# A transformer layer on one core: a new order of each engine's program, and two banks for the first two x2 turns

**Profiler page.** How to read it: one execution, slowest core, us unless ns; L and a number is a source line. 1 busy time by engine, 2 the same in 40 slices (tenths; PEclk the granted TensorE clock), 3 DMA queues, 4 the chain that set the end, 5 groups by cost and what they waited for, 6 DMA issues and landing times.

```text
span 252.2 us, 6895 instructions
## 1 busy us (share of the span) xinstructions
PE 234.6 (93%) x2203; PEld 217.3 (86%) x2203; DVE 186.8 (74%) x468; ACT 171.0 (68%) x471; POOL 116.0 (46%) x208
## 2 busy tenths in 40 slices
PE   6887776999799999999999999999999999999995
PEld 2665555999799998999999999999899999998995
DVE  6588877578977778778786888778877877675352
ACT  4789778876677768676957776776867695652231
POOL 0455976149661647146434536163714651243240
PEclk9799995899999999999999999999999999999999
DMA  6894442000001000100010000000010001000101
GB/s 188 291 406 145 122 132 83 0 3 1 3 1 44 0 3 1 42 0 0 0 42 0 0 0 27 14 0 0 0 42 0 0 0 45 0 3 0 42 3 42
DMA packets 6400, 10.86 MB, mean 43 GB/s; under 512 B 1136, under 2 KB 2032, under 8 KB 6256
## 3 DMA queue, kind: packets, MB, share of 16 engines
q1 hardware_dynamic: 5952, 10.32, 11.6%
q10 hardware_dynamic: 432, 0.34, 0.6%
HBM read 8.55 MB, written 2.10 MB: 42 GB/s over the span
## 4 chain that ended last, share of the span: by engine, by line
PE 59%; ACT 17%; DVE 12%; issue 9%; DMA 2%; ACTq 1%; DVEq 0%
PE mlp_ps L659 13%; PE mlp_ps L661 12%; PE mlp_ps L660 12%; ACT probs L472 7%; PE half_ps L729 5%; DVE raw_max L965 3%; PE half_ps L720 2%; DVE h_lo L929 2%; DVE minus_max L968 2%; PE half_ps L738 2%; PE mlp_ps L774 2%; DMA lnw_sb<-in_ln_w_dram 2%; ACT m_hi L517 2%; ACT wgu_sb L512 1%; ACT q_st L466 1%
## 5 line engine op out<-in xcount | busy, mean ns | idle before, releaser
L659 PE MATMUL mlp_ps<-h_hi,wgu_hi 128*128 (+1 forms) x256 | 76.3, 298 | 0.0
L660 PE MATMUL mlp_ps<-h_lo,wgu_hi 128*128 (+1 forms) x256 | 72.3, 282 | 0.0
L661 PE MATMUL mlp_ps<-h_hi,wgu_lo 128*128 (+1 forms) x256 | 72.2, 282 | 0.0
L472 ACT ACTIVATE probs<-half_ps,minus_max,unscale 128x128 f32<-128x128 f32 x120 | 45.2, 466 | 21.9 <-DVE minus_max L968 21.9
L339 POOL TENSOR_TENSOR m_lo<-wgu_sb,m_hi 128x512 fp32r<-128x512 f32 x31 | 40.0, 1289 | 42.7 <-ACT m_hi L517 42.7
L659 PEld LDWEIGHTS mlp_ps<-h_hi,wgu_hi 128*128 128x128 f32 x256 | 48.4, 189 | 1.4
L660 PEld LDWEIGHTS mlp_ps<-h_lo,wgu_hi 128*128 128x128 f32 x256 | 48.6, 190 | 0.0
L661 PEld LDWEIGHTS mlp_ps<-h_hi,wgu_lo 128*128 128x128 f32 x256 | 48.5, 189 | 0.0
L1034 DVE SCALAR_TENSOR_TENSOR wgu_sb<-wgu_sb,mlp_ps 128x512 f32<-128x512 f32 x32 | 22.0, 687 | 34.5 <-ACT wgu_sb L512 34.5
L659 PE MATMUL mlp_ps<-wd_hi,m_hi 128*128 128x256 f32 x128 | 38.0, 297 | 0.0
L660 PE MATMUL mlp_ps<-wd_lo,m_hi 128*128 128x256 f32 x128 | 35.9, 281 | 0.0
(11 more groups left out here) (154 smaller groups left out, 541.5 us busy)
## 6 DMA issues: line engine op xcount, KB each, us to landing
wgu_sb<-in_wgu_dram SPq DMA_DIRECT2D x2, 1024.0 KB, 7.3
xT_sb<-in_xT_dram SPq DMA_DIRECT2D x7, 256.0 KB, 3.0
x_sb<-in_x_dram SPq DMA_DIRECT2D x7, 256.0 KB, 3.1
out_dram<-x_sb SPq DMA_DIRECT2D x7, 256.0 KB, 2.0
wd_sb<-in_wd_dram SPq DMA_DIRECT2D x1, 1024.0 KB, 10.5
tw_sb<-in_tw_dram SPq DMA_DIRECT2D x2, 256.0 KB, 3.6
wqkv_sb<-in_wqkv_dram ACTq DMA_DIRECT2D x1, 320.0 KB, 3.5
x_sb<-in_x_dram SPq DMA_DIRECT2D x2, 128.0 KB, 3.4
```

The lines of the kernel that those rows point to most:

```text
L472: e = nc.scalar.activation(probs[:, h], head_bank(t, i)[:, (h % HH) * S:(h % HH + 1) * S], ACT.Exp, bias=minus_max[:, h:h + 1], scale=unsc ...
L659: nc.tensor.matmul(out_ap, a_hi, b_hi, start=first, stop=False)
L660: nc.tensor.matmul(out_ap, a_hi, b_lo, start=False, stop=False)
L661: return nc.tensor.matmul(out_ap, a_lo, b_hi, start=False, stop=last)
```

**Old kernel.**

| | before |
|---|---|
| median of the runs | 256.02 us |
| the profiled execution: own time, span | 253.96 us, 252.2 us |
| busy in the span: TensorE, VectorE, ScalarE, GpSimd | 234.6, 186.8, 171.0, 116.0 us |
| 0 to 60 us: TensorE busy, granted clock | 48.27 us, 0.91 |
| 20 to 36 us: ScalarE busy, TensorE busy | 13.96 us, 12.73 us |
| 230 to 252 us: TensorE busy | 19.53 us |

**Computes.**

```python
def ada_rms(x, t, w, tw):                     # t: (16, 256), one row for each sequence
    n = x * rsqrt(mean(square(x), -1) + 1e-6)
    return n * (w * (1.0 + t @ tw.T))[:, None, :]

h = ada_rms(x, cond, ln1_w, ln1_tw)
q, k, v = h @ Wq.T, h @ Wk.T, h @ Wv.T        # 8 heads of q, 1 of k and v, 32 wide
q, k = rope(q, pos), rope(k, pos)
attn = softmax(q @ k.T / sqrt(32))            # within a sequence, no mask
x = x + (attn @ v) @ Wo.T                     # "x2" in the kernel
h = ada_rms(x, cond, ln2_w, ln2_tw)
return x + (silu(h @ Wg.T) * (h @ Wu.T)) @ Wd.T     # 1024 wide inside
```

**Modification.**

`schedule`, `part` and the table `PIECES` go away. Each of the four compute engines gets a list of calls written out for the prologue and the first group, for the loop body over groups 2 to 6, and for the last group with its MLP. The functions called stay the same but for these: the turn of x2 of sequence 1 uses bank 2 of the MLP's banks and no longer waits for the low part of sequence 0's; the fillers read a zeroed float16 tile of their own (`warm`), two matmuls of 256 columns for one of 512; the first scale product (`ada_scale(0)`) no longer waits for the load of the norm weights, which has a semaphore of its own; and the last subtraction of VectorE becomes the function `last_low`. The core of the diff, with TensorE's list in full ahead of the first group and the loop body:

```diff
-SPARE = dict(before_ada=7, before_qkv=6, ...)
-PIECES = (((0, 0, 0, 1, 1, 2, 2, 3), (0, 2, 1, 1, 1, 1, 1, 4)), ((1, 1, 1, 1, 0, 2, 2, 5), (0, 2, 1, 1, 1, 1, 1, 4)),
-          ((1, 1, 1, 1, 0, 2, 2, 5), (0, 2, 3, 0, 2, 0, 5, 0)))
+SPARE = dict(before_ada=9, before_qkv=4, ...)
...
+        def x2_bank(t):
+            return mlp_ps[:, 2 if second(t) else 3, 0]
...
             def v_unscales():
+                pool.wait_ge(unscale_done, 1)
...
-                    hi = nc.scalar.activation(h2_hi[:, pick(t), c], mlp_ps[:, 3, 0, c * S:(c + 1) * S].unsqueeze(1), ACT.Copy,
+                    hi = nc.scalar.activation(h2_hi[:, pick(t), c], x2_bank(t)[:, c * S:(c + 1) * S].unsqueeze(1), ACT.Copy,
...
+            def warm_pair():
+                for half in range(2):
+                    nc.tensor.matmul(mlp_bank[1][:, half * TOK:(half + 1) * TOK], warm[:, 0:P], warm[:], start=True, stop=True)
             def keep_warm(n):
                 for _ in range(n):
-                    nc.tensor.matmul(mlp_bank[1], wqkv_hi[:, 0, 0:P],
-                                     wqkv_hi[:].rearrange("p c n -> p (c n)")[:, 0:2 * TOK], start=True, stop=True)
+                    warm_pair()
...
                 if isinstance(t, int) and t < 2:
                     wait(pe, ctx_done, 4)
-                    wait(pe, h2_lo_done, t)
...
-                pe.wait_ge(*((ld_tw2, 16) if n else (ld_cond, 48)))
+                pe.wait_ge(*((ld_tw2, 16) if n else (ld_cond, 32)))
...
             project_qkv(0, 0)
+            ada_scale(1)
             project_qkv(1, 1)
-            ada_scale(1)
+            keep_warm(5)
+            turn_qk(0)
             keep_warm(4)
-            turn_qk(0)
-            keep_warm(5)
             scores(0)
+            turn_qk(1)
             project_qkv(2, 0)
-            turn_qk(1)
+            scores(1)
+            keep_warm(2)
             turn_probs(0, 0)
             keep_warm(4)
-            scores(1)
             turn_probs(0, 1)
-            keep_warm(5)
+            keep_warm(7)
+            turn_probs(1, 0)
             context(0, 0)
+            keep_warm(1)
             context(0, 1)
-            turn_probs(1, 0)
+            keep_warm(1)
             turn_probs(1, 1)
-            keep_warm(4)
+            turn_context(0, True)
+            keep_warm(2)
             context(1, 0)
-            turn_context(0, True)
+            keep_warm(1)
             context(1, 1)
+            keep_warm(3)
             project_out(0, True)
             turn_context(1, True)
             project_out(1, True)
             turn_qk(2)
+            keep_warm(4)
+            scores(2)
             turn_x2(0, 0, None)
-            keep_warm(2)
-            scores(2)
             project_qkv(3, 1)
-            keep_warm(2)
             turn_x2(1, 1, None)
-            schedule(pe, part)
+            keep_warm(4)
+            turn_probs(2, 0)
+            mlp_piece(0, 0, True)
+            mlp_piece(0, 1, True)
+            turn_probs(2, 1)
...
+            with pe.Fori(2, G - 1) as g:
+                turn_probs(2 * g, 0)
+                mlp_piece(g - 2, 20, True)
+                turn_probs(2 * g, 1)
+                turn_x2(2 * g - 1, 1, NPAIR * (g - 2 + 1))
+                mlp_piece(g - 2, 21, True)
+                mlp_piece(g - 2, 22, True)
+                mlp_piece(g - 2, 23, True)
+                context(2 * g, 0)
+                mlp_piece(g - 1, 0, True)
+                turn_qk(2 * g + 1)
+                context(2 * g, 1)
+                mlp_piece(g - 1, 1, True)
+                mlp_piece(g - 1, 2, True)
+                mlp_piece(g - 1, 3, True)
+                turn_context(2 * g, True)
+                scores(2 * g + 1)
+                mlp_piece(g - 1, 4, True)
+                mlp_piece(g - 1, 5, True)
+                project_out(2 * g, True)
+                project_qkv(2 * g + 2, 0)
+                turn_probs(2 * g + 1, 0)
+                mlp_piece(g - 1, 6, True)
+                mlp_piece(g - 1, 7, True)
+                turn_probs(2 * g + 1, 1)
+                mlp_piece(g - 1, 8, True)
...
```

More of the change, by code:

```diff
@@ new lines, in _ @@
+            split_v(3)
+            rstd1_of(5, 1)
+            weight_low(range(9, 10))
+            rope_sum(4)
+            rstd2_of(2, 0)
+            qk_low(4)
+            low_of_pair(0, 0)
+            low_of_pair(0, 1)
+            weight_low(range(10, 11))
+            low_of_pair(0, 2)
+            split_v(4)
+            weight_low(range(11, 12))
+            rstd2_of(3, 1)
+            low_of_pair(0, 3)
+            rope_sum(5)
+            with pool.Fori(2, G - 1) as g:
+                qk_low(2 * g + 1)
+                rstd1_of(2 * g + 2, 0)
+                split_v(2 * g + 1)
+                rstd2_of(2 * g, 0)
+                rope_sum(2 * g + 2)
+                qk_low(2 * g + 2)
+                low_of_pair(g - 1, 0)
+                split_v(2 * g + 2)
+                low_of_pair(g - 1, 1)
+                low_of_pair(g - 1, 2)
+                rstd1_of(2 * g + 3, 1)
+                rstd2_of(2 * g + 1, 1)
+                low_of_pair(g - 1, 3)
+                rope_sum(2 * g + 3)
@@ L415, in _ @@
+            qk_low(15)
+            split_v(15)
+            low_of_pair(6, 0)
+            rstd2_of(14, 0)
+            low_of_pair(6, 1)
+            low_of_pair(6, 2)
+            rstd2_of(15, 1)
+            low_of_pair(6, 3)
+            low_of_pair(7, 0)
+            low_of_pair(7, 1)
+            low_of_pair(7, 2)
         @block.scalar
@@ new lines, in _ @@
+            k_out(3)
+            q_out(3)
+            c_high(2)
+            square1(5, 1, 2)
+            high_of_pair(0, 0)
+            weight_high(W_SCALAR[5:6])
+            exps(3, 0)
+            tanh_of_pair(0, 1)
+            qkv_out(4, 0)
+            exps(3, 1)
+            square2(2, 0)
+            p_high(3, 0)
+            p_high(3, 1)
+            qk_high(4)
+            tanh_of_pair(0, 2)
+            norm2_high(2)
+            high_of_pair(0, 1)
+            weight_high(W_SCALAR[6:7])
@@ new lines, in _ @@
+            k_out(4)
+            q_out(4)
+            weight_high(W_SCALAR[7:8])
+            norm1_high(5, 1, 2)
+            c_high(3)
+            high_of_pair(0, 2)
+            tanh_of_pair(0, 3)
+            exps(4, 0)
+            square2(3, 1)
+            exps(4, 1)
+            high_of_pair(0, 3)
+            qkv_out(5, 1)
+            with act.Fori(2, G - 1) as g:
+                norm1_high(2 * g + 2, 0, g + 1)
+                p_high(2 * g, 0)
+                p_high(2 * g, 1)
+                norm2_high(2 * g - 1)
+                qk_high(2 * g + 1)
+                k_out(2 * g + 1)
+                square1(2 * g + 2, 0, g + 1)
+                q_out(2 * g + 1)
+                tanh_of_pair(g - 1, 0)
+                c_high(2 * g)
+                norm1_high(2 * g + 3, 1, g + 1)
+                exps(2 * g + 1, 0)
+                exps(2 * g + 1, 1)
+                p_high(2 * g + 1, 0)
+                square2(2 * g, 0)
+                qkv_out(2 * g + 2, 0)
+                tanh_of_pair(g - 1, 1)
+                p_high(2 * g + 1, 1)
+                qk_high(2 * g + 2)
+                high_of_pair(g - 1, 0)
+                tanh_of_pair(g - 1, 2)
+                norm2_high(2 * g)
+                k_out(2 * g + 2)
+                q_out(2 * g + 2)
+                high_of_pair(g - 1, 1)
+                c_high(2 * g + 1)
+                square1(2 * g + 3, 1, g + 1)
+                high_of_pair(g - 1, 2)
+                tanh_of_pair(g - 1, 3)
+                exps(2 * g + 2, 0)
+                square2(2 * g + 1, 1)
+                qkv_out(2 * g + 3, 1)
+                exps(2 * g + 2, 1)
+                high_of_pair(g - 1, 3)
@@ new lines, in _ @@
+            p_high(14, 0)
+            norm2_high(13)
+            p_high(14, 1)
+            qk_high(15)
+            k_out(15)
+            q_out(15)
+            c_high(14)
+            tanh_of_pair(6, 0)
+            exps(15, 0)
+            exps(15, 1)
+            tanh_of_pair(6, 1)
+            high_of_pair(6, 0)
+            square2(14, 0)
+            p_high(15, 0)
+            p_high(15, 1)
+            tanh_of_pair(6, 2)
+            norm2_high(14)
+            high_of_pair(6, 1)
+            c_high(15)
@@ L655, in _ @@
+            high_of_pair(6, 2)
+            tanh_of_pair(6, 3)
+            square2(15, 1)
+            high_of_pair(6, 3)
+            norm2_high(15)
+            tanh_of_pair(7, 0)
+            high_of_pair(7, 0)
+            tanh_of_pair(7, 1)
+            tanh_of_pair(7, 2)
+            high_of_pair(7, 1)
+            high_of_pair(7, 2)
+            tanh_of_pair(7, 3)
+            high_of_pair(7, 3)
         @block.tensor
@@ new lines, in _ @@
+            context(2, 1)
+            mlp_piece(0, 4, True)
+            turn_qk(3)
+            mlp_piece(0, 5, True)
+            turn_context(2, True)
+            mlp_piece(0, 6, True)
+            scores(3)
+            project_qkv(4, 0)
```

(237 more changed lines are left out.)

287 lines of the change are left out of this document (59 added, 228 removed).

**Outcome.** Run time went down by 2.6%.

The median falls from 255.84 us (254.08 to 256.75, 4 runs) to 248.87 us (248.39 to 249.39, 4 runs). The ratio of the times is 0.9736, with a 95% interval of 0.968 to 0.9792, so the change makes the kernel 7.0 us faster.

The account below looks back on a forecast made before the run. TensorE was taken as the limit in the loop, with movable idle time ahead of it. Gains of 2.4 + 2.6 + 0.9 + 2 + 0.5 = 8.4 us, from 256.0 us, gave 247.6 us (242.5 to 254.0).

Parts of the forecast that it names:

- The shared bank: Ahead of the loop: the turn of sequence 1's x2 loses its 2.41 us wait with a bank of its own; 2.4 us.
- The clock: From 39.17 to about 45.4 us, at about half speed: no gap and four pairs of fillers give about 2.6 us.
- The fillers ahead of the first projection: At 8.18 us, six fillers hold the first projection up; four instead of six give about 0.9 us.
- Scores and exponentials issued earlier: First 60 us: these and row maxima issued earlier recover some 2 us of the other 9.3 us of TensorE idle time.
- The loop: Five rounds with TensorE work unchanged: at most some 1.4 us of idle time to give back, 0.5 us gain counted.
- The last group: Last group and tail: taken as already dense, so nothing was counted there.

**Why the prediction was right in its time, and where its reasons were wrong.**

The time was forecast as 247.6 us (242.5 to 254.0) and came out at 248.87 us. The direction and the place, ahead of the loop, were right. Of the five terms of the sum, the largest two, for the shared bank and for the clock, were not there in their size, and most of the gain has a cause that the sum did not name.

**Main cause.** The gain is made ahead of the loop: with the new prologue and first group, and the old loop and last group behind them, the kernel took 250.23 us against 255.67 us, 5.4 of the 7.0 us. There the first group's MLP starts earlier, and ScalarE's and VectorE's programs are reordered with it. From the first output projection to the loop it takes 34.26 us instead of 38.30 us, 4.04 of the 5.57 us by which the last MLP product came earlier, and the first MLP product comes 10.75 us after the first output projection instead of 14.49 us. Before, TensorE first did all turns and contexts of sequence 2, waiting between them, and then began on the MLP; after, MLP pieces fill those waits. The first tanh of ScalarE follows at once. ScalarE's timelines, first before, then after:

```profile
50.67 0.60 ACT L512 ACTIVATE wgu_sb<-mlp_ps 128x512 f32<-128x512 f32 x1
```
```profile
43.73 0.60 ACT L516 ACTIVATE wgu_sb<-mlp_ps 128x512 f32<-128x512 f32 x1 [0.17 <-PE mlp_ps L719]
```

It runs 6.9 us earlier, because its MLP pieces are done earlier and the weight copies that stood ahead of it in one block are spread out: the last product it needs started at 48.53 us before and at 43.41 us after, 5.1 us of the 6.9, and the rest is ScalarE's own order. Moving the pieces alone is not enough: with MLP pieces moved forward in the old kernel and ScalarE left as it was, the first product came at 41.62 us, but the first tanh only at 53.02 us; TensorE then waited 2.47 us for a free bank and nothing was gained (ratio 1.0032, 0.9997 to 1.0068), nor with the two banks added (1.0047, 1.0 to 1.0094). With the pieces moved back in the new kernel all of the gain was lost (256.13 against 248.87 us), but there the clock fell to 0.50 as well, so that run does not part the order from the clock. No run has ScalarE's and VectorE's new order behind TensorE's old one with the clock held, so how the gain divides between them stays open.

**The shared bank (2.4 us forecast).** This step was wrong. The 2.41 us wait of sequence 1's x2 turn was the longest single wait of TensorE, but it hid another: the turn of the probabilities behind it needs exponentials that end little earlier. With banks of their own in the old kernel, that turn waited 1.43 us and the time stayed (ratio 0.9999, 0.9957 to 1.004). With one bank put back into the new kernel the time stayed too (249.02 against 248.87 us); TensorE waited 1.83 us for the bank, but the first MLP product, which needs VectorE's low part of the second turn, came 10.74 us after the first output projection for 10.75 us with two banks. VectorE was busy with row maxima and their scaling in between, and set that time either way: it was busy 4.06 of the 4.10 us from 35.7 to 39.8 us. What would end the next wait was never asked.

**The clock (2.6 us forecast).** The fall is real; before, the granted clock read 0.50 from 40 to 44 us (columns as in the earlier trace rows):

```profile
40.00:44.00 4.00, 3.09 (x29) 2.35 (x28) 2.79 (x9) 2.88 (x10) 3.35 (x6) 0.50 0.02 7
```

With it gone, the granted clock from 36 to 46 us rose from 0.66 to 1.00. The term was too large. With fillers alone in the old kernel's gap, the clock stood at 1.00 in that stretch and the time fell by 1.5 us, not clear of noise (ratio 0.997, 0.993 to 1.001); in the profiled execution the stretch from the first output projection to the loop was 0.45 us shorter. Most of the slow stretch was not TensorE's to shorten: its turns ended earlier, and it waited 1.19 us for VectorE. In the new kernel without two groups of fillers the clock read 0.62 from 40 to 44 us in the traced execution, the longest of four (250.56 us), and the median was 248.15 us all the same. The Trainium skill says on the page TensorE: Matmul & The Clock Gate, in the section on the clock gate, that the throttled state is the default and that activity releases it. The traces agree so far: the granted clock fell to 0.50 behind the 2.41 us of idle time, and read 1.00 where fillers ran through it.

**The fillers ahead of the first projection (0.9 us forecast).** The first projection came 1.17 us earlier (9.17 for 10.34 us), but only 0.60 us was left at the first output projection. This opening shifts by itself: in another execution with the same new prologue, the first output projection came at 31.18 us, so 0.60 us can't be told from that shift.

**Scores and exponentials issued earlier (2 us forecast).** This is the term that stands nearest to the main cause, and it was too small and named the wrong work: what fills the waits is the MLP, not the attention.

**The loop (0.5 us gain forecast).** It is bound by TensorE, as said, but the sign was wrong: its five rounds took 136.82 us for 136.32 us. The wait for exponentials, 0.26 us a round, is gone; the time came back in other places. It is not that transposes and MLP products alternate more finely: MLP products come in 12 stretches a round, for 14 before, and ten of them in either kernel have their successor after about 0.20 us instead of 0.12 us. In the new round two starts come late:

```profile
122.50 0.38 PE L717 MATMUL mlp_ps<-h_hi,wgu_hi 128*128 x1 [0.15 <-issue]
...
138.96 0.44 PE L812 MATMUL bank_a<-ident_sb,ctx_n 128*128 128x128 f32 x2
```

The MLP product starts 0.34 us behind the last matmul of a context (0.03 us before), and the turn of the context 0.43 us behind the last MLP product (0.12 us before); both come back in the later rounds. They outweigh the wait that is gone, but no run took them away.

**The last group (nothing forecast).** It gained 1.43 us (44.96 to 43.53 us). TensorE's idle time of 0.6 us went; the other 0.8 us lie in its busy time, and no run shows where. The step that failed is the reading of a dense stage as a finished one. The new loop and last group paid only behind the new prologue and first group: behind the old ones the loop grew by 1.45 us and the median stayed at 255.76 us.

That the sum of 8.4 us came near the 7.0 us of the medians was luck: terms that were not there made up for terms that were missing. The profiled executions differ by 5.6 us only. The other 1.4 us are not in these two traces, but the old order's executions differ more among each other. In four of six traces with the old prologue the first output projection came at 29.62 to 29.67 us, the execution of before among them, and in the other two at 30.87 and 31.12 us. In one of these, of 257.01 us (old order, banks alone), the stretch from there to the loop took 40.07 us for 38.30 us besides, and the granted clock read 0.50 from 44 to 48 us and 0.71 from 48 to 52 us. That this is the rest was not tested.

**What to carry to other kernels.**

Before a wait is counted as gain, ask what ends next on the same engine: here a 2.41 us wait for a bank stood in front of a wait for exponentials, and removing it alone gave nothing. When work is moved forward on one engine to fill waits, move its consumers on the other engines too: MLP pieces moved on TensorE alone came back as a 2.47 us wait, since the tanh stood behind weight copies on ScalarE. Compare traces by marks that both kernels have, since the opening of a run can shift all later times by 2 us.

**What the runs showed of the hardware that was not expected.**

A small operation of VectorE can last as long as a large one of GpSimd that runs beside it. In the new prologue the normalisation of x2 (L1180) took 0.35 us for one sequence and 1.43 us for the next, which began within 0.02 us of GpSimd's subtraction of a weight and ended 0.14 us behind it. VectorE's and GpSimd's timelines of the kernel after:

```profile
32.97 0.35 DVE L1180 TENSOR_SCALAR x2n<-x_sb,rstd 128x256 f32<-128x256 f32 x1 [0.27 <-POOL rstd L325]
...
35.58 1.43 DVE L1180 TENSOR_SCALAR x2n<-x_sb,rstd 128x256 f32<-128x256 f32 x1
```
```profile
35.60 1.27 POOL L339 TENSOR_TENSOR wgu_lo<-wgu_sb,wgu_hi 128x512 fp32r<-128x512 f32 x1
```

The 1.08 us more are most of the 1.24 us for which the turn of x2 still waits. The scaling of the row maxima (L1139), ahead of the low part of x2 on which the first MLP product waits, is stretched in the same way, to 1.05 us from 0.32 us for the one before it:

```profile
38.16 1.05 DVE L1139 TENSOR_SCALAR minus_max<-raw_max,unscale 128x4 f32<-128x4 f32 x1
```
```profile
37.91 1.28 POOL L339 TENSOR_TENSOR wgu_lo<-wgu_sb,wgu_hi 128x512 fp32r<-128x512 f32 x1
```

Not every operation of VectorE is: two that read the MLP's banks (L1205, L1212) took 0.68 and 0.69 us from 44.91 us on, inside two GpSimd subtractions from 43.85 to 46.38 us, and 0.69 us each from 230.35 us on with none beside them. In the last group the new order moved a normalisation and a subtraction apart: before, the last normalisation took 1.31 us from 228.31 us beside a GpSimd subtraction from 228.19 us; after, it took 0.35 us. The Trainium skill states on the page Trainium Architecture — The Big Picture, in the section "What this means for kernel authors", that VectorE and GpSimd contend for one shared pair of ports, and that it is an exclusive lock. The stretched rows agree with it; no run here took the GpSimd operation away.

The granted clock of a view can read full while TensorE is slow. In an execution with the new prologue and the old loop it is 1.00 from 12 to 16 us, yet the products of the projection follow each other every 0.27 us there, and every 0.14 to 0.15 us from 20 us on:

```profile
12.00:16.00 4.00, 4.00 (x18) 3.74 (x18) 2.29 (x6) 2.49 (x6) 0.78 (x3) 1.00 1.05 398
```
```profile
14.57 0.47 PE L721 MATMUL mlp_ps<-wqkv_hi,h_lo 128*128 128x320 f32 x1
14.84 0.47 PE L719 MATMUL mlp_ps<-wqkv_hi,h_hi 128*128 128x320 f32 x1
...
20.48 0.31 PE L721 MATMUL bank_a<-wqkv_hi,h_lo 128*128 128x320 f32 x1
20.62 0.31 PE L719 MATMUL bank_a<-wqkv_hi,h_hi 128*128 128x320 f32 x1
```

The distance between starts is the safer reading of TensorE's pace in the first microseconds of a run. What made it slow there no run isolated.
